# A graph attention layer on one core: VectorE's operations reordered in both passes, TensorE's sums and a table load moved

**Profile.** One profiled execution on the slowest core, in us unless ns is written; L12 is line 12 of the kernel. 1 busy time (PEld: TensorE's weight loads), 2 busy tenths in 40 slices (PEclk: granted clock), 3 DMA queues, 4 the chain that ended last, 5 costly groups with the idle time before them and its releaser, 6 DMA issues. The chain is left out here.

```text
span 5288.9 us, 133236 instructions
## 1 busy us (share of the span) xinstructions
PE 3759.7 (71%) x32600; PEld 2231.0 (42%) x32601; DVE 4161.4 (79%) x13296; ACT 2255.7 (43%) x4671; POOL 2957.6 (56%) x4304
## 2 busy tenths in 40 slices
PE   1357775777777777777877787787677777777276
PEld 1223333444444444444444444444444444444133
DVE  5667775888888888888888888888677777777677
ACT  1001113666666666666666666665122222222033
POOL 4522224777777777777777777777333333333444
PEclk9589997888888888888888888888899999999555
DMA  7643336444444444444444444443444444444454
GB/s 146 193 119 116 111 98 181 146 146 145 144 143 144 142 143 141 143 141 139 142 141 138 137 138 134 138 101 94 118 121 123 121 120 123 121 114 113 125 158 128
DMA packets 494872, 705.14 MB, mean 133 GB/s; under 512 B 154517, under 2 KB 410746, under 8 KB 494689
## 3 DMA queue, kind: packets, MB, share of 16 engines
q0 software_dynamic: 127232, 390.85, 25.4%
q1 hardware_dynamic: 362626, 308.64, 20.9%
q10 hardware_dynamic: 4956, 5.01, 0.3%
HBM read 510.06 MB, written 234.01 MB: 141 GB/s over the span
## 5 line engine op out<-in xcount | busy, mean ns | idle before, releaser
L1171 POOL DMA_INDIRECT back_rows<-rowb x976 | 1024.7, 1050 | 464.8 <-issue 333.9
L1161 POOL DMA_INDIRECT kvr<-node_rows,rowb x976 | 1074.9, 1101 | 337.7 <-issue 275.1
L1224 PE MATMUL e_ps<-table,hot_t 128*128 x1952 | 953.9, 593 | 267.0 <-ACT rowb L1327 206.4
L1327 ACT COPY rowb<-e_ps 128x446 f32<-128x446 f32 x976 | 493.0, 533 | 893.7 <-PE e_ps L1224 893.5
L1183 POOL COPY acc<-accq 128x57 f32 x976 | 263.7, 270 | 785.0 <-DVE accq L1506 665.4
L1247 PEld LDWEIGHTS tp_ps<-less_ident,tops 128*128 128x128 f32 x3904 | 506.9, 194 | 420.5 <-DVE tops L1469 305.2
L1234 PE MATMUL st_ps<-ident,masked 128*128 128x128 f32 x1952 | 376.8, 324 | 407.6 <-DVE masked L1407 398.2
L1239 PE MATMUL tp_ps<-masked,ident 128*128 128x512 f32 x976 | 642.0, 747 | 0.0
L1502 DVE SCALAR_TENSOR_TENSOR accq<-accq,keepf,av_ps 128x57 f32<-128x57 f32 x1952 | 507.4, 260 | 161.0 <-ACT keepf L1314 79.4
L1247 PE MATMUL tp_ps<-less_ident,tops 128*128 128x128 f32 x3904 | 544.6, 283 | 103.0 <-DVE tops L1469 103.0
L1460 DVE TENSOR_REDUCE tmax<-st_ps 128x4 f32<-128x512 f32 x488 | 337.6, 692 | 310.7 <-PE st_ps L1234 308.3
(11 more groups left out here) (268 smaller groups left out, 7320.4 us busy)
## 6 DMA issues: line engine op xcount, KB each, us to landing
rowb<-back_rows SPq DMA_DIRECT2D x976, 132.5 KB
acc_slots<-accq SPq DMA_DIRECT2D x244, 178.0 KB, 2.7
w<-weights_all SPq DMA_DIRECT2D x68, 479.0 KB
rT<-etime SPq DMA_DIRECT2D x976, 3.5 KB
kvr<-node_rows,rowb POOLq DMA_INDIRECT x976
back_rows<-rowb POOLq DMA_INDIRECT x976
table<-node_rows SPq DMA_DIRECT2D x2, 5463.5 KB, 29.9
w_both<-in_L_gnn_Wa_dram SPq DMA_DIRECT2D x19, 512.0 KB, 4.0
```

What stands on the lines that cost most here:

```text
L1161: nc.gpsimd.indirect_dma_start(kvr[j][:, tile, 0:ROWT], None, node_rows, bass.IndirectOffsetOnAxis(rowb[j][:, tile, ROWB - 1:ROWB].bitcast ...
L1171: nc.gpsimd.indirect_dma_start(back_rows, bass.IndirectOffsetOnAxis(rowb[j][:, tile, ROWB:ROWB + 1].bitcast(I32), 0), rowb[j][:, tile, VOF ...
L1224: nc.tensor.matmul(e_ps[tile % 2][:, 0:2 * PART], hot_t[j][:, tile, :], table[:, at(blocks[tile]), :].rearrange("p o k -> p (o k)"), start ...
L1327: nc.scalar.copy(rowb[j][:, tile, 0:ROWK].rearrange("p (c k) -> p c k", c=2)[:, :, 0:PART], e_ps[tile % 2][:, 0:2 * PART].rearrange("p (c ...
```

**Timings so far.**

| what | value |
|---|---|
| time, median of 3 runs (lowest to highest) | 5293.18 us (5287.95 to 5302.68) |
| profiled execution, its own time | 5290.95 us |
| its span | 5288.9 us |
| busy share of the span: PE, DVE, ACT, POOL | 71%, 79%, 43%, 56% |
| granted TensorE clock, mean | 0.863 |
| walk: forward products of the first and of the 244th quad start at | 854.4 us, 3695.3 us |
| second pass: masks of the first and of the 244th quad start at | 3732.2 us, 4907.3 us |
| the table's two loads, issue to landing | 29.9 us |

**Computes.**

```python
row, col = edge_index[0], edge_index[1]
K, Q, V = (typed_linear(x, W, b, node_type) for W, b in ((Wk, bk), (Wq, bq), (Wv, bv)))
e0, e1, e2 = (time_emb(edge_attr[:, i], w_time, b_time) for i in range(3))
def edge_msgs(Kn, Qn, Vn, ek, eq):
    k = concatenate([Kn, ek], 1).reshape(-1, H, DK)
    q = concatenate([Qn, eq], 1).reshape(-1, H, DK)
    att = einsum('ehd,ed->eh', k, q.sum(axis=1)) / SQRT_DK
    return att, concatenate([Vn, ek], 1).reshape(-1, H, DK)
att, v = edge_msgs(K[row], Q[col], V[row], e1, e2)
att_i, v_i = edge_msgs(K[col], Q[row], V[col], e2, e1)
res = concatenate([(v * seg_softmax(att, col, n)[:, :, None]).reshape(-1, H * DK), e0], 1)
res_i = concatenate([(v_i * seg_softmax(att_i, row, n)[:, :, None]).reshape(-1, H * DK), e0], 1)
agg = segment_sum(res, col, n) + segment_sum(res_i, row, n)
# then a typed linear layer over agg, a residual and two layer norms
```

**Change tried.** In the walk VectorE's order becomes: target one-hot, window one-hot, tile maximum, same-window flags, new tops, drops, fractions, accumulation, indices, sums of the queries, backward scores, forward scores, masks. In the second pass it becomes: windows, window one-hot, tile maximum, flags, new tops, drops, masks, accumulation. TensorE takes `sums` first in the walk, and behind `turn_scores` and `hold_scores` in the second pass. The table is loaded through ScalarE's queue instead of SyncE's, and TensorE waits for it at the first expansion.

```diff
@@ block.sync
-                    by_block = node_rows.rearrange("(b p) c -> p b c", p=P)
                     sp.dma_start(wb[:, 0, :], w_time.partition_broadcast(8)).then_inc(S["freq_in"], 16)
                     sp.dma_start(wb[:, 1, :], b_time.partition_broadcast(8)).then_inc(S["freq_in"], 16)
-                    sp.dma_start(table[:, :, 0:PART], by_block[:, :, 0:PART]).then_inc(S["tab_in"], 16)
-                    sp.dma_start(table[:, :, PART:], by_block[:, :, STRIDE:ROWT]).then_inc(S["tab_in"], 16)
@@ block.tensor, expand
+                        if isinstance(k, int) and m == 0:
+                            pe.wait_ge(S["tab_in"], 32)
@@ block.tensor, loops
                 if forth:
-                    pe.wait_ge(S["tab_in"], 32)
-                    loop(pe, [(turn_scores, 1), (hold_scores, 1), (sums, 0), (find_blocks, 3), (expand(0), 3),
+                    loop(pe, [(sums, 0), (turn_scores, 1), (hold_scores, 1), (find_blocks, 3), (expand(0), 3),
                               (take_tops, 1), (expand(1), 3), (expand(2), 3), (expand(3), 3), (distances, 5),
                               (records, 5)])
                 else:
-                    loop(pe, [(sums, 0), (turn_scores, 1), (hold_scores, 1), (take_tops, 1)])
+                    loop(pe, [(turn_scores, 1), (hold_scores, 1), (sums, 0), (take_tops, 1)])
@@ block.scalar
+                if forth:
+                    by_block = node_rows.rearrange("(b p) c -> p b c", p=P)
+                    act.dma_start(table[:, :, 0:PART], by_block[:, :, 0:PART]).then_inc(S["tab_in"], 16)
+                    act.dma_start(table[:, :, PART:], by_block[:, :, STRIDE:ROWT]).then_inc(S["tab_in"], 16)
@@ block.vector, products (c = 0 forth, c = 1 back)
                     if c:
-                        dve.wait_ge(S["score_f"], k + 1)
+                        wait(dve, S["score_f"], k)
                     else:
-                        wait(dve, S["score_b"], k)
+                        dve.wait_ge(S["score_b"], k + 1)
@@ scores_forth waits for prod_done 2 * k + 2, scores_back for 2 * k + 1 (before: the reverse)
@@ block.vector, loops
-                top_chain = [(tile_max, 1), (new_tops, 1), (drops, 1)]
                 if forth:
-                    loop(dve, [*top_chain, (target_hot, 4), (fractions, 4), (window_hot, 3), (same_window, 0),
-                               (accumulate, 0), (indices, 4), (sum_queries, 2), (scores_forth, 2),
-                               (scores_back, 2), (mask_scores, 2)])
+                    loop(dve, [(target_hot, 4), (window_hot, 3), (tile_max, 1), (same_window, 0), (new_tops, 1),
+                               (drops, 1), (fractions, 4), (accumulate, 0), (indices, 4), (sum_queries, 2),
+                               (scores_back, 2), (scores_forth, 2), (mask_scores, 2)])
                 else:
-                    loop(dve, [(windows, 2), (window_hot, 2), *top_chain, (same_window, 0), (accumulate, 0),
-                               (mask_scores, 2)])
+                    loop(dve, [(windows, 2), (window_hot, 2), (tile_max, 1), (same_window, 0), (new_tops, 1),
+                               (drops, 1), (mask_scores, 2), (accumulate, 0)])
```

More of the change, by code:

```diff
@@ L1441, in products, with scores_back @@
                                             ).then_inc(S["prod_done"], 1)
+                def scores_back(it, j, k):
+                    products(1, it, j, k)
+                    dve.wait_ge(S["prod_done"], 2 * k + 1)
+                    nc.vector.tensor_reduce(rowb[j][:, :, SOFF:NOFF],
+                                            prod[:].rearrange("p t (h d) -> p t h d", h=HEADS),
+                                            AX.X, ALU.add).then_inc(S["score_b"], 1)
                 def scores_forth(it, j, k):
                     products(0, it, j, k)
-                    dve.wait_ge(S["prod_done"], 2 * k + 1)
+                    dve.wait_ge(S["prod_done"], 2 * k + 2)
                     wait(dve, S["masked"], k - 1)
@@ L1448, in scores_forth @@
                                             AX.X, ALU.add).then_inc(S["score_f"], 1)
[L1450 to L1455, removed]
                 def tile_max(it, j, k):
```

**After the run.** Change in run time: -4.5%.

The changed kernel took 5055.72 us (median of 4 runs, 5048.88 to 5059.28) against 5295.99 us for the kernel before, measured beside it. The ratio is 0.9547 with a 95% interval of 0.9531 to 0.9564, so about 240 us were saved. The profiled execution's span is 5056.5 us, 232.4 us under the span of before.

A forecast was written before the change was run, and what follows sets the result against it. The prediction took GpSimd to pace the walk at about 11.1 us and expected 4.24 us in the second pass. 5293 - 146 - 146 - 5 gave about 4996 us, 8 times in 10 between 4890 and 5130 us.

The forecast's parts named there:

- the table's queue: At the start: loading the table on another queue overlaps the first records with its load, saving about 5 us.
- this term: Second pass: masks fill the first wait, flags shorten the third; period 4.84 to 4.24 us, saving 146 us.
- TensorE's ring of tops, weights, held scores and sums: Second pass: TensorE's chain of these operations needs about 3.8 us, so it fits the expected 4.24 us.
- The walk's term: Walk: backward scores first remove GpSimd's waits for VectorE; GpSimd then paces at about 11.1 us, saving about 146 us.
- 0.4 us either way: Walk: how the new phases of gathers and VectorE's products meet moves the period by some 0.4 us.
- The other side: Both products stall a GpSimd job every quad; walk loses 125 us, second pass gains 50, about 5370 us; slower: 0.06.

**Why the prediction was right or wrong.**

The forecast was 4996 us, from 146 us saved in the walk, 146 us in the second pass and 5 us by the table's queue. Measured were 5055.72 us, 240 us less than before, inside the stated range of 4890 to 5130 us. In the profiled executions, which differ by 232 us, the walk saved 66 us less than forecast, the second pass 16 us more, the table's queue at most 2 us of its 5, and the program reached its first pass 14 us later by chance.

**The main cause of the gain is the second pass**, where VectorE's masks ahead of the accumulation and TensorE's turning ahead of the sums remove two waits together. With only these two orders changed the kernel took 5131.64 instead of 5293.01 us, 161 us less. With VectorE's order alone it was 38 us less, with TensorE's alone nothing (ratio 1.0007, interval 0.9997 to 1.0017). The reading behind the forecast was right: VectorE stood still 0.33 us a quad for the keep factor and 0.26 us for the turned scores, and both waits went to zero. That each order is worth little without the other was not in the forecast. The expected period was 4.24 us, the measured one 4.17; this term was 16 us too small. The forecast had TensorE's ring of tops, weights, held scores and sums at 3.8 us, under the period. That fits, as VectorE waited for TensorE 0.0 us before the maximum and 1.1 us in 700 before the accumulation.

**The walk's term was the step that failed.** The forecast said that VectorE could fall to about 10.2 us, that GpSimd would stop it at 11.1 us instead of 11.69, and that the walk would save 146 us. It saved 80 us, at 11.36 us. The mechanism was right and the size was off. GpSimd does stop it: halving both score reductions took 0.93 us a quad off VectorE in the changed kernel and left the period at 11.41 us; the same cut in the kernel before took the period only from 11.69 to 11.46 us. What was mis-sized is GpSimd's job time. The forecast took the 0.59 us a quad that the profile puts on VectorE as the wait and held the jobs at their old 8.62 us a quad. The wait went altogether, 0.67 us of it: in the changed kernel each job follows the one before after 0.305 us. But the jobs grew to 8.97 us a quad, and 8.97 + 8 x 0.305 = 11.41 us is the period to within 0.05 us. The forecast had allowed 0.4 us either way for how the jobs meet VectorE's operations; the 0.35 us came on the bad side.

**The stretch of the jobs comes from VectorE's products and masks.** In the timeline of the changed kernel a scatter that began inside a product took 1.76 us and a gather that began inside the masks 1.25 us, while a gather that began 0.03 us ahead of the next product took 0.99 us:

```profile
2400.67 1.09 DVE L1440 TENSOR_TENSOR prod<-rowb,qsum 128x896 f32<-128x896 f32 x1
...
2400.89 1.76 POOL L1168 DMA_INDIRECT back_rows<-rowb  x1 [0.30 <-issue]
2401.79 1.09 DVE L1448 TENSOR_REDUCE rowb<-prod 128x16 f32<-128x896 f32 x1
2402.96 0.99 POOL L1158 DMA_INDIRECT kvr<-node_rows,rowb  x1 [0.30 <-DVE rowb L1448]
2402.99 1.09 DVE L1440 TENSOR_TENSOR prod<-kvr,qsum 128x896 f32<-128x896 f32 x1
2404.11 1.09 DVE L1456 TENSOR_REDUCE score<-prod 128x16 f32<-128x896 f32 x1
2404.25 1.02 POOL L1168 DMA_INDIRECT back_rows<-rowb  x1 [0.30 <-issue]
...
2405.29 0.69 DVE L1409 TENSOR_TENSOR masked<-far_w,score 128x512 f32<-128x512 f32 x1
2405.58 1.25 POOL L1158 DMA_INDIRECT kvr<-node_rows,rowb  x1 [0.31 <-issue]
```

The first scatter ends at 2402.65, 0.89 us after the product's end at 2401.76, and the last gather 0.85 us after the masks' end. The scatter that began inside the second reduction took its usual 1.02 us. Call what the jobs take above the median of a job (0.98 us a gather, 1.02 us a scatter) their stretch, and sort the jobs from 1400 to 3400 us by the VectorE operation that was running when they began:

| a job began inside | stretch before, us a quad | after |
|---|---|---|
| a product | 0.58 | 0.68 |
| the masks | 0.05 | 0.25 |
| the sums of the queries or the window one-hot | 0.01 | 0.05 |
| any other operation, or none | under 0.01 | under 0.01 |

The operations that stretch a job here all have two inputs in SBUF. Over half of the growth is the masks: a job began inside 47 of 171 of them before and inside 127 of 175 after. The forecast reckoned with the products alone. No run changed the masks by themselves; for the products an experiment shows the price: with both products halved instead of the reductions, VectorE lighter by the same 0.93 us, the walk's period fell to 10.73 us, and the execution took 4888.86 us instead of 5054.89. The Trainium skill, page "SBUF — State Buffer", section "Who interferes with whom", says that a VectorE instruction with two SBUF inputs contends with a GpSimd instruction that reads SBUF, and that a reduction does not contend on this chip. The trace agrees on both: the jobs, which read their offsets from SBUF, stretch inside a product, 1.76 us against 1.02, and halving the reductions left the stretch about where it was, 0.98 to 1.04 us a quad.

**The other side did not come, but its mechanism is there.** The forecast's slow case was that both products stall a job in every quad and the walk loses 125 us. The stretch rose from 0.63 us a quad to 0.98, not by 1.7, because the second product, which follows a reduction, mostly begins just after a job has: within 0.15 us in 127 of 175 quads, while a job began inside it in 48.

**The table's queue brought about 2 us instead of 5.** From the `maps_f` store near the end of `prepare` to the first mask it took 76.3 us before and 74.4 after; in the three experiments that left the walk and the queue alone it took 76.0 to 76.5 us. The walk's new orders are in this stretch too, so what the queue is worth by itself is not shown. The loads themselves took 31.5 us against 29.9, and the first expansion still waits for them.

**The start** was 14.0 us later at that store in the profiled execution. This is no work of the change: the store's time lay between 779.6 and 798.9 us in eight executions that all have the same code up to it.

**What to carry to other kernels.**

When the engine that paces a loop has idle gaps, look for the next engine's sum of busy and issue time before counting the gaps as gain: here 1.5 us of gaps a quad were worth 0.33 us, because GpSimd had only 0.67 us of slack and lost half of it again to the engine that was now better packed. A wait that carries an engine's name can be the ordinary pause before a job: look at its longest, not at its sum. In software pipelines of several engines, a reordering on one engine can be worth nothing without its counterpart on the other (38 us and 0 us alone, 161 us together), so follow each wait to what stands ahead of its producer in the producer's own list. When work is to be taken from a paced loop, ask which operations hold up the pacing engine: the same 0.93 us was worth nothing in the reductions and 0.6 us in the products. After a reordering, count again which of its jobs begin inside such operations.

**What the runs showed of the hardware.**

A GpSimd indirect DMA job took 0.98 us (gather) or 1.02 us (scatter) by the median and 0.30 us idle between two, so eight of them take 10.4 us; of the changed kernel the longest took 1.9 us. A job that began inside a VectorE product ended by the median 0.85 us after the product did. A job that began inside a reduction, the scan or the accumulation took its usual time.

GpSimd's small copies in the second pass grew too, by the mean from 270 and 200 ns to 305 and 234 ns, when the period fell from 4.84 to 4.17 us. Here too it is the masks: of the changed kernel, 4000 to 4600 us, a copy that began inside the masks took 0.72 us against the usual 0.23 and 0.20 us. One of them:

```profile
4299.51 0.69 DVE L1409 TENSOR_TENSOR masked<-far_w,rowb 128x512 f32<-128x512 f32 x1
4299.55 0.71 POOL L1182 COPY time<-accq 32x32 f32 x1
```

GpSimd was idle 325 of these 600 us, and the rows of VectorE's main waits in this pass name no wait for it.

TensorE's mean granted clock in the walk was lower after the change, 0.83 against 0.87 of full speed (1400 to 3400 us), with TensorE busy 1657 us of 2000 against 1568; in the second pass it was 1.00 in both. Whether the lower clock costs anything in a walk that GpSimd paces was not tried.
